# Softmax by exponentials with bias and accumulated sums, and score-weight padding by DMA, in layers 1 and 2 of an attention stack

## The edit

In layers 1 and 2 (units 6 to 17) VectorE writes the negated maxima, ScalarE scales them to a bias, and then takes six or eight exponentials of 40 columns straight from PSUM, each with its own bias and with its sum accumulated; VectorE's subtraction and its sum over the exponentials are gone there. TensorE's next scores wait for these exponentials in place of the subtraction. The blocks of `q_hi` and `q_lo` of these units are filled by DMAs that SyncE issues, in place of ScalarE's copies.

```diff
@@ sync @@
+            def spread(k):
+                n = tiles(k) * SPT
+                if k == STREAMS:
+                    sp.wait_ge(q_lo_zeroed, PAD_BUFS)
+                sp.wait_ge(scores_ready, k - PAD_BUFS + 1)
+                x_lo_wait(sp, k)
+                buf = x0 if layer(k) == 0 else x_hi
+                sp.dma_start(q_columns(q_hi, k), by_sample(x_columns(buf, k), n)).then_inc(q_hi_loaded[k % PAD_BUFS], 16)
+                if layer(k) > 0:
+                    sp.dma_start(q_columns(q_lo, k), by_sample(x_columns(x_lo, k), n)).then_inc(q_lo_loaded[k % PAD_BUFS], 16)
@@ scalar @@
-                for buf, q in ((x0, q_hi),) if layer(k) == 0 else ((x_hi, q_hi), (x_lo, q_lo)):
-                    ins = act.activation(q_columns(q, k), by_sample(x_columns(buf, k), tiles(k) * SPT), ACT.Copy)
-                ins.then_inc(q_done, 1)
+                act.activation(q_columns(q_hi, k), by_sample(x_columns(x0, k), tiles(k) * SPT), ACT.Copy).then_inc(q_done, 1)
...
+            def exp_by_bias(k):
+                th = tiles(k) * H
+                act.wait_ge(neg_max_done, biases_to(k))
+                act.activation(exp_bias[:, k % 2, 0:th], neg_max[:, 0:th], ACT.Copy, scale=S_SCALE).then_inc(exp_bias_done, 1)
+                for done in probs_done:
+                    act.wait_ge(done, k - 1)
+                act.wait_ge(rsum_done, k)
+                act.wait_ge(exp_bias_done, biases_to(k))
+                for a in range(th):
+                    ins = act.activation(expd[:, k % 2, a, :], s_ps[0:P, a * F:(a + 1) * F], ACT.Exp, scale=S_SCALE,
+                                         bias=exp_bias[:, k % 2, a:a + 1], accum_out=ssum[:, a:a + 1])
+                ins.then_inc(exp_done, 1)
...
             def slot(k):
                 copy_v_hi(k - 2)
-                spread(k + 1)
                 copy_y_hi(k + 1, 0)
@@ vector @@
-                dve.tensor_reduce(smax[:, 0:th], scores, AX.X, ALU.max).then_inc(max_done, 1)
+                if by_bias(k):
+                    dve.tensor_reduce(neg_max[:, 0:th], scores, AX.X, ALU.max, negate=True).then_inc(neg_max_done, 1)
+                else:
+                    dve.tensor_reduce(smax[:, 0:th], scores, AX.X, ALU.max).then_inc(max_done, 1)
...
             def invert_sums(k):
-                dve.wait_ge(sum_done, k + 1)
+                if by_bias(k):
+                    dve.wait_ge(exp_done, k + 1)
+                else:
+                    dve.wait_ge(sum_done, k + 1)
...
                 maxima(k)
                 moments(k - 3)
-                shift(k)
                 copy_y_lo(k + 1, 0, 1)
                 copy_y_lo(k + 1, 1, 2)
-                sum_exps(k)
                 statistics(k - 2, 0)
@@ tensor, scores(k) @@
-                pe.wait_ge(q_done, k + 1)
+                if spread_by_dma(k):
+                    pe.wait_ge(q_hi_loaded[k % PAD_BUFS], 16 * loads_to(k, True))
+                    if layer(k) > 0:
+                        pe.wait_ge(q_lo_loaded[k % PAD_BUFS], 16 * loads_to(k, False))
+                else:
+                    pe.wait_ge(q_done, k + 1)
                 if exists(k - 1):
-                    pe.wait_ge(shift_done, k)
+                    if by_bias(k - 1):
+                        pe.wait_ge(exp_done, k)
+                    else:
+                        pe.wait_ge(shift_done, shifts_to(k - 1))
```

More of the change, by code:

```diff
@@ L98, in build @@
         smax = sb("smax", [P, TH])
+        neg_max = sb("neg_max", [P, TH])
+        exp_bias = sb("exp_bias", [P, 2, TH])
         shifted = sb("shifted", [P, TH, F])
@@ L150, in build @@
         q_done = sem("q_done")
+        q_hi_loaded = [sem(f"q_hi{b}_loaded") for b in range(PAD_BUFS)]
+        q_lo_loaded = [sem(f"q_lo{b}_loaded") for b in range(PAD_BUFS)]
         pt_padded = sem("pt_padded")
@@ L173, in build @@
         shift_done = sem("shift_done")
+        neg_max_done = sem("neg_max_done")
+        exp_bias_done = sem("exp_bias_done")
         exp_done = sem("exp_done")
@@ L232, in loaded_once, with by_bias, shifts_to, biases_to @@
             return k < 3
+        def by_bias(k):
+            return layer(k) > 0
+        def shifts_to(k):
+            return sum(not by_bias(n) for n in range(k + 1))
+        def biases_to(k):
+            return sum(by_bias(n) for n in range(k + 1))
         def at_once(k):
@@ L266, in q_window, with spread_by_dma, loads_to @@
             return buf[:, k % PAD_BUFS, at:at + WIDE]
+        def spread_by_dma(k):
+            return k >= 6
+        def loads_to(k, high):
+            return sum(1 for n in range(k + 1) if spread_by_dma(n) and n % PAD_BUFS == k % PAD_BUFS and (high or layer(n) > 0))
         def by_sample(ap, n):
@@ L311, in _ @@
             sp.dma_start(read_out_in[:], read_out).then_inc(read_out_loaded, 16)
+            def spread(k):
[8 more added lines that the diff above has]
+                    sp.dma_start(q_columns(q_lo, k), by_sample(x_columns(x_lo, k), n)).then_inc(q_lo_loaded[k % PAD_BUFS], 16)
+            for k in range(UNITS):
+                if spread_by_dma(k):
+                    spread(k)
             sp.wait_ge(out_ready, 1)
@@ L503, in spread @@
                     act.wait_ge(q_hi_zeroed, 1)
-                if k == STREAMS:
-                    act.wait_ge(q_lo_zeroed, PAD_BUFS)
                 if exists(k - PAD_BUFS):
@@ L539, in copy_y0_lo @@
                 act.activation(y_lo[:, 0, 0:cols], y_ps[:, 0:cols], ACT.Copy).then_inc(y_lo_copied, 1)
+            def exp_by_bias(k):
[10 more added lines that the diff above has]
+                ins.then_inc(exp_done, 1)
             def exp(k):
+                if by_bias(k):
+                    exp_by_bias(k)
+                    return
                 th = tiles(k) * H
-                act.wait_ge(shift_done, k + 1)
+                act.wait_ge(shift_done, shifts_to(k))
                 if exists(k - 2):
@@ L669, in begin @@
                 copy_v_hi(3)
-                spread(6)
                 copy_y_hi(6, 0)
@@ L699, in end @@
                 sum_weighed(12)
-                spread(17)
                 copy_y_hi(17, 0)
@@ L801, in shift @@
                 scores = s_ps[0:P, 0:th * F].rearrange("p (a f) -> p a f", f=F)
-                dve.wait_ge(max_done, k + 1)
+                dve.wait_ge(max_done, shifts_to(k))
                 dve.tensor_tensor(shifted[:, 0:th, :], scores,
@@ L1006, in end @@
                 moments(13)
-                shift(16)
                 scale_dots(12)
@@ L1010, in end @@
                 copy_y_lo(17, 1, 2)
-                sum_exps(16)
                 statistics(14, 0)
@@ L1018, in end @@
                 centre_dots(13)
-                shift(17)
                 moments(14)
@@ L1022, in end @@
                 scale_dots(13)
-                sum_exps(17)
                 invert_sums(17)
```

## The computation

```python
for l in range(3):                                   # x: [512 samples, 40 fields, 64 or 128]
    q, k, v = (heads(x @ W.T) for W in (Wq, Wk, Wv)) # 2 heads of 64
    att = softmax(einsum('bhfd,bhgd->bhfg', q, k) / sqrt(64), axis=-1)   # 40 x 40 a head
    o = relu(einsum('bhfg,bhgd->bhfd', att, v) + x @ Wr.T)
    x = (o - mean) * rsqrt(var + 1e-5) * lnw + lnb
y = sigmoid(x.reshape(512, 40 * 128) @ Wf.T + bf)
```

## The kernel as it stood

| what | before |
|---|---|
| median of 3 runs | 112.33 us (112.21 to 112.48) |
| the profiled execution's own time | 112.23 us |
| its span on the slowest core | 110.5 us |
| granted TensorE clock, mean of the core | 0.990 |
| busy in the span: TensorE matmuls, VectorE, ScalarE, GpSimd | 99.9, 103.8, 94.1, 86.4 us |
| the same between 60 and 80 us | 20.00, 20.00, 18.73, 17.07 us |
| transfers of the main queue | 1309 packets, 1.90 MB, 7.2% of 16 engines' span |

### One profiled run, no edit

One profiled execution on the slowest core, in us unless ns is written; L12 is line 12 of the kernel. 1 busy time (PEld: TensorE's weight loads), 2 busy tenths in 40 slices (PEclk: granted clock), 3 DMA queues, 4 the chain that ended last, 5 costly groups with the idle time before them and its releaser, 6 DMA issues. The chain is left out here.

```text
span 110.5 us, 4021 instructions; the slowest of 8 cores (109.6 to 110.5 us)
## 1 busy us (share of the span) xinstructions
PE 99.9 (90%) x1416; PEld 81.2 (73%) x1416; DVE 103.8 (94%) x351; ACT 94.1 (85%) x257; POOL 86.4 (78%) x146
## 2 busy tenths in 40 slices
PE   5899799999899999999999999999999999996700
PEld 1337577887778797879798989797888897974600
DVE  5785989999999999999999999999999999999992
ACT  4655999999899899989898898998999887859950
POOL 6950399599999999999687999798999747569770
PEclk9999999999999999999999999999999999999996
DMA  3789100000000000000000000000000000000000
GB/s 84 90 183 328 34 0 6 3 9 0 3 0 6 0 0 6 0 6 0 0 9 3 0 6 0 0 6 0 0 6 0 9 0 3 9 0 0 0 0 0
DMA packets 1408, 2.23 MB, mean 20 GB/s; under 512 B 309, under 2 KB 1005, under 8 KB 1389
## 3 DMA queue, kind: packets, MB, share of 16 engines
q1 hardware_dynamic: 1309, 1.90, 7.2%
q10 hardware_dynamic: 80, 0.09, 0.2%
HBM read 1.99 MB, written 0.00 MB: 18 GB/s over the span
## 5 line engine op out<-in xcount | busy, mean ns | idle before, releaser
L384 POOL TENSOR_TENSOR probs<-expd,rsum_own 120x480 f32<-120x480 f32 (+1 forms) x36 | 32.5, 925 | 1.5 <-POOL rsum_own L372 0.2
L534 ACT ACTIVATE y_hi<-y_ps 128x480 f16<-128x480 f32 (+1 forms) x36 | 18.9, 538 | 4.9 <-PE s_ps L1198 2.3
L395 POOL TENSOR_TENSOR rstd<-var_eps,minus_half 120x4 f32<-120x4 f32 (+1 forms) x18 | 17.2, 958 | 6.4 <-ACT var_eps L594 6.2
L1198 PE MATMUL s_ps<-y_hi,q_hi 128*128 128x80 f16 x198 | 21.4, 205 | 0.8 <-DVE y_lo L789 0.8
L1198 PE MATMUL s_ps<-y_lo,q_hi 128*128 128x80 f16 x198 | 21.4, 205 | 0.0
L401 POOL TENSOR_SCALAR normed<-o_sb,neg_mean,rstd 120x128 f32<-120x128 f32 x44 | 19.3, 453 | 2.1 <-POOL rstd L395 2.1
L832 DVE TENSOR_TENSOR pt_lo<-pt_ps,pt_hi 120x480 f16<-120x480 f32 (+3 forms) x25 | 19.8, 806 | 0.3 <-ACT pt_hi L565 0.2
L1198 PEld LDWEIGHTS s_ps<-y_hi,q_hi 128*128 128x128 f16 x198 | 18.7, 102 | 1.8 <-ACT y_hi L534 1.2
L1198 PEld LDWEIGHTS s_ps<-y_lo,q_hi 128*128 128x128 f16 x198 | 18.6, 102 | 0.4 <-issue 0.2
L789 DVE TENSOR_TENSOR y_lo<-y_ps,y_hi 128x480 f16<-128x480 f32 (+1 forms) x32 | 18.2, 603 | 0.3 <-ACT y_hi L534 0.2
L565 ACT ACTIVATE pt_hi<-pt_ps 120x480 f16<-120x480 f32 (+1 forms) x36 | 17.8, 554 | 0.2 <-PE pt_ps L1210 0.2
(11 more groups left out here) (137 smaller groups left out, 300.5 us busy)
## 6 DMA issues: line engine op xcount, KB each, us to landing
w_in<-in_w SPq DMA_DIRECT2D x2, 256.0 KB, 6.8
x_t<-in_x SPq DMA_DIRECT2D x1, 420.0 KB, 7.4
x_t<-in_x SPq DMA_DIRECT2D x2, 120.0 KB, 4.8
x_t<-in_x SPq DMA_DIRECT2D x1, 240.0 KB, 6.4
read_out_in<-in_read_out SPq DMA_DIRECT2D x1, 180.5 KB, 7.5
w_qk_in<-in_w_qk SPq DMA_DIRECT2D x1, 128.0 KB, 2.5
w_vr_in<-in_w_vr SPq DMA_DIRECT2D x1, 128.0 KB, 5.7
x_t<-in_x ACTq DMA_DIRECT2D x1, 90.0 KB, 2.7
```

The source lines that it names most:

```text
L384: pool.tensor_tensor(probs[:, half * TILES:half * TILES + nt, :, :], expd[:, k % 2, own, :].rearrange("p a (s f) -> p a s f", s=1).to_broa ...
L395: pool.tensor_tensor(rstd[:, k % NORM_BUFS, 0:nt], var_eps[:, k % 2, 0:nt], minus_half[:, 0:nt], ALU.pow).then_inc(rstd_done, 1)
L534: act.activation(y_hi[:, h, 0:cols], y_ps[:, h * 512:h * 512 + cols], ACT.Copy).then_inc(y_hi_copied, 1)
L1198: ins = pe.matmul(s_ps[:, t * H * F:(t + 1) * H * F], xs, y, start=(s == 0 and m == 0), stop=(s == SPT - 1 and m == len(parts) - 1))
```

## Timing with the edit

Change in run time: +23.6%.

| | before | after |
|---|---|---|
| median, same chip | 112.41 us (112.21 to 112.66, 4 runs) | 139.13 us (138.86 to 139.38, 4 runs) |
| ratio | 1 | 1.2365, 95% interval 1.2321 to 1.2409 |
| span of the profiled execution, slowest core | 110.5 us | 137.3 us |
| of it: to the first key copy of unit 6 / eleven slots to that of unit 17 / the rest | 32.96 / 58.49 / 19.05 us | 31.71 / 82.16 / 23.43 us |
| granted TensorE clock in these three | 1.00 / 1.00 / 0.94 | 1.00 / 0.94 / 0.84 |

What follows compares the result with a forecast made beforehand. Full TensorE and VectorE and a TensorE-ScalarE loop bound the 5.4 us slot; the loop grows 1.0 to 1.6 us, less slack 0.8 us a slot, over 11 to 12 slots about 9 us: 121 us, range 114 to 138 us.

Steps and rivals of the forecast that it cites:

- The bound and the loop: Layers 1 and 2: TensorE and VectorE busy without gap; a loop through TensorE and ScalarE about matches the 5.4 us slot.
- ScalarE's spared copies and VectorE's spared work: VectorE loses about 0.8 us a slot, ScalarE two copies of some 0.45 us before the key copies; loop gains nothing.
- The price of one exponential: One 40-column exponential with its read-out on ScalarE, put at 0.22 us: eight take 1.8 us, six 1.3 us.
- The slack: What ScalarE's part between key copies and relu may grow before the slot lengthens; taken as about 0.5 us.
- The DMAs: 3072 pieces a unit: at 20 ns each the transfer just fits the slot; at 40 ns the time passes 140 us.
- The way to the other side: Relu has more slack, VectorE alone limits; its 0.8 us a slot returns as 0.3 us, near 109 us; faster 0.10.

## Review

### Why the prediction missed the size

The prediction added 9 us to the kernel and gave 121 us; the kernel took 139.1 us, 26.7 us more than before. On the slowest core the slots of layers 1 and 2 grew by 19.2 us where the clock was held, by 4.5 us more through the lower clock, the end grew by 4.4 us, and the start was 1.25 us shorter.

**The main cause.** In each slot of layers 1 and 2 (a slot is one step of the pipeline, in which each engine handles units of 3 or 4 tiles) ScalarE takes six or eight exponentials of 40 columns, each followed by the read-out of its sum, in place of one exponential. With bias copy and wait eight took 2.48 us where the one took 0.36 us, and they stand ahead of the relu that TensorE's values wait for. With one exponential for the whole unit, all else as changed and the sums back on VectorE, the kernel took 115.4 us; with eight and no read-outs 126.1 us; with eight and their read-outs, the change itself, 139.1 us. So 23.7 of the 26.7 us come with the count of the exponentials and their read-outs. The exponentials alone, without the DMA fills, took 138.5 us.

**The bound and the loop: right.** The prediction said that TensorE and VectorE are full and that a loop of scores and keys, key copies, exponential, relus and values sets the slot at about 5.4 us. After the change TensorE waits for the relu in ten of the eleven slots (1.72 us in the one read). That slot grew from 5.38 us (scores at 57.53 to scores at 62.91 us) to 7.27 us (67.37 to 74.64 us), by 1.89 us. That is the growth on ScalarE, 2.12 us, less the slack of 0.2 to 0.3 us.

**ScalarE's spared copies and VectorE's spared work: right as far as tried.** The prediction gave nothing for the copies into the padded weights that ScalarE no longer makes, nor for VectorE's subtraction and sum. With the copies put back on ScalarE in place of the DMAs, the time hardly moved (138.5 against 139.1 us). With VectorE's sum put back and the eight exponentials kept without read-outs, the slot read fell by 0.72 us, all of the 0.73 us of the read-outs, so the sum cost nothing. The subtraction was not put back by itself.

**The price of one exponential: the step that failed first.** The prediction put 0.22 us on an exponential of 40 columns with its read-out, from the time that copies without a bias from memory took to the next instruction, and 1.0 to 1.6 us on the loop. Measured: 0.18 us for the exponential with a bias from memory and 0.09 us for the read-out, 0.27 us together, so 2.17 us for eight in place of 1.8 us. The bias copy and the wait for its result took 0.31 us, where the forecast's upper end left 0.16 us for both (1.6 us less 1.8 us for the eight, plus 0.36 us for the one). On the loop it came to 2.12 us. The Trainium skill, in "ScalarE: Activation LUTs", section "What ACT_TABLE_LOAD costs", gives 280 ns + 0.833 ns a column for an ACTIVATE whose bias is a per-partition pointer, of which about 93 ns are for the pointer; an estimate from it for 40 columns is 313 ns. The trace agrees, with 306 ns for the exponentials without read-outs (median of 88), but to the next one they took 0.18 us, only about 0.05 us more than the 0.13 us that are left of the prediction's 0.22 us when the read-out's 0.09 us are taken off.

**The slack: too large.** The prediction took 0.5 us. In the kernel before, the values start 0.75 us after the relus (61.60 against 60.85 us); after the change, where they truly wait, 0.48 us after them (73.32 against 72.84 us). So the slack was 0.27 us. Together with the price, 0.8 us a slot became 1.7 us in the mean where matmuls of zeros held the clock ((77.66 - 58.49) / 11), over eleven slots 19 us in place of 9.

**The end: left out of the sum.** The prediction counted 11 to 12 slots and nothing behind them. The last key copies to the last instruction took 23.4 us, 4.4 us more than before: units 16 and 17 have their fourteen exponentials there. With eight exponentials without read-outs in place of one, the end took 20.9 us, and with one exponential a unit 19.0 us, as before the change.

**The clock: left out of the sum.** The gaps that the exponentials tear into TensorE's work let its clock fall to 1.2 GHz in some slots (granted clock 0.81 over a slot), and such a slot is 1.6 us longer. With matmuls of zeros in the gaps the clock held at 1.00 over the slots, and the kernel took 136.0 us, 3.1 us less. With the exponentials' sums taken by VectorE and no read-outs, where the gaps were 0.49 to 1.45 us, it held at 1.00 as well. The Trainium skill, in "TensorE: Matmul & The Clock Gate", section "HAM oscillation — how this bites in real kernels", describes a kernel in which waits for DMAs between blocks of matmuls put TensorE back to half clock each time. The trace agrees in part, with waits for the relu in place of DMAs: the clock was 0.81 and 0.82 over two slots with gaps of 2.16 and 1.99 us, but 1.00 on core 5 over a slot with a gap of 2.17 us.

**The DMAs: bounded from too far a row.** The prediction held the upper end of its range for transfers at 20 to 40 ns a piece. They land after 2.9 and 3.3 us in the median, inside the slot, and the 34176 packets that the change added took 10.7 ns each (22.4% of the 16 engines' span of 137.3 us, less 7.2% of that of 110.5 us). Alone they cost 1.7 us (114.1 against 112.4 us), 1.1 us of it in one slot where TensorE waited for a late one; that one took 5.4 us from its issue to landing. The range was passed at its upper end, but by exponentials and clock and not by transfers.

**The way to the other side** that the prediction named, more slack at the relu than 0.5 us and VectorE as the only limit, did not come: the slack was less, 0.27 us, and VectorE went from 103.8 to 97.3 us busy while the time rose. No run took work from VectorE without adding some to ScalarE.

**What stays open.** How much of the end's 4.4 us is clock: the fourteen read-outs there take some 1.3 us, and without them the end was 2.6 us shorter, at a granted clock of 0.95 in place of 0.84; but with the copies into the padded weights back on ScalarE, and the read-outs there, it took 23.4 us at 0.90 as well. Single transfers land late where a packet of an instruction queue runs at the same time; no run kept the two apart.

### What to carry to other kernels

Count instructions, not elements, when work moves to ScalarE: eight pieces of 40 columns cost 2.17 us where one of 320 cost 0.43 us from PSUM, and a third of the 2.17 us was the read-outs of the sums. Then look at what stands behind them in that engine's order: here the relu, on which a full TensorE waits, paid for all but 0.2 to 0.3 us of what was added a slot, while 0.9 us of spared copies ahead of a wait and 0.4 us of VectorE's spared sum were worth nothing. Add what the gaps on TensorE take through its clock, and check which later producer waits for the buffer that the slower reader now holds.

### What was not expected of the hardware

- A read-out of the accumulator behind an exponential of 40 columns takes 0.09 us of ScalarE's time (0.27 against 0.18 us to the next one), half of what the exponential itself takes.
- A gap of 1.7 us ahead of the values left the clock at 1.00 in the slot that was read, while it was 0.81 and 0.82 over two slots with gaps of 2.16 and 1.99 us, yet on core 5 the first of these slots had a gap of 2.17 us and no fall, so the length of one gap does not tell; in the kernel without read-outs, with gaps of 0.49 to 1.45 us, it held at 1.00 over all eleven slots.
- 3072 pieces of 80 bytes from SBUF to SBUF, in two transfers of 1536, land in 2.9 and 3.3 us; in the kernel before a load of 128 KB with 1 KB a partition landed in 2.5 us. But a single transfer took 5.4 us: its last 62 pieces started 1.16 us after the others were done, while a packet of 16 KB of an instruction queue ran. Of 576 pairs of such transfers 59 paused for over 0.5 us, all of them during such a packet.
